# One block per hop, window numbers packed in a word, the head mask as a product over five rows

## The diff under test

- The three blocks of a hop become one. The left matrices are made at its start, in the tile loop's own PSUM banks; the closing arithmetic stands at its end.
- The first tail indices are copied at the very start of the block, ahead of the left matrices.
- The last states are loaded by two queues, SyncE's (13 windows) and ScalarE's (12), and their addresses are read into registers before the wait for the last state store. The squares are shared between VectorE and ScalarE, and the normalized rows are made by one factor. The table for the next hop is stored at the end of the block, in two parts.
- The head mask of a tile is no longer made by VectorE (`masks`) and added by four bf16 matmuls. One bf16 matmul over five rows gives -BIG times the square of (node - head), with the squares split in two bf16 parts. The five rows of each tile are prepared once after the counting stage, stored to HBM, and loaded by one more DMA per tile; their counterpart `head_sq` is made in the sorting stage.
- The two window numbers of a tile are packed in one word; SyncE reads it once and takes the numbers out by shift and mask.
- The bound of free semaphores under which a clearing block is put in is 64 instead of 45.

The core of the diff:

```diff
-    FEW = 45
+    FEW = 64
...
+            of_tile = window_row[:, :].rearrange("p (t u) -> p t u", u=HS)
+            for u in range(1, HS):
+                c.link(nc.vector.scalar_tensor_tensor(of_tile[:, :, 0], of_tile[:, :, u], 32.0 ** u, of_tile[:, :, 0], ALU.mult, ALU.add))
+            c.link(nc.vector.tensor_copy(k.windows_of[:, :], of_tile[:, :, 0]))
...
+            c.link(nc.vector.tensor_scalar(k.head_sq[:, :], sq_sum[:, :], -BIG, None, ALU.mult))
...
+            for r, (row, made) in enumerate(((0, 1), (0, 1), (1, 2), (2, 3), (3, 4))):
+                sp.wait_ge(head_rows_ready, made)
+                sp.dma_start(d.head_rows[r, 0:full * P, :].rearrange("(g c) l -> c g l", c=P), head_rows[row][:, 0:full, :]).then_inc(tables_out, 16)
...
+            nc.vector.memset(head_rows[0][:, :, :], 1.0).then_inc(head_rows_ready, 1)
+            c.add(nc.vector.tensor_tensor(square_i[:, :, :], head_at[:, :, :], head_at[:, :, :], ALU.mult))
+            nc.vector.tensor_copy(head_rows[1][:, :, :], head_at[:, :, :]).then_inc(head_rows_ready, 1)
+            dve.wait_ge(dve_step, c.base + c.n)
+            for n, keep in enumerate((255 << 8, 255)):
+                c.link(nc.vector.tensor_scalar(square_part[:, :, :], square_i[:, :, :], keep, None, ALU.bitwise_and))
+                nc.vector.tensor_copy(head_rows[2 + n][:, :, :], square_part[:, :, :]).then_inc(head_rows_ready, 1)
+                dve.wait_ge(head_rows_ready, 3 + n)
...
-def hop_left(nc, k, d, qw, nodes, aggT, table, scale):
...
-def hop_edges(nc, d, k, kw, rel_hi_mid, rel_lo, table, result):
+def hop_edges(nc, d, k, qw, kw, rel_hi_mid, rel_lo, table, nodes, cols, result, scale_x, again):
...
+            sp.dma_start(d.left[W, :, :], k.zeros[:, :]).then_inc(left_out, 16)
+            for w0, w1 in ((0, 4), (4, 12), (12, W)):
+                sp.wait_ge(leftT_ready, -(-w1 // 4))
+                sp.dma_start(d.left[w0:w1, :, :].rearrange("w f n -> f w n"),
+                             leftT[:, w0 * P:w1 * P].rearrange("f (w n) -> f w n", n=P)).then_inc(left_out, 16)
+
             def load(s):
                 b = s.slot(6)
                 since(sp, hot_ready, s, 6)
                 sp.dma_start(kinds[b][:, :],
                              type_rows[bass.ds(s.t, 1), :].rearrange("s x -> (s x)").partition_broadcast(P)).then_inc(loads_in[b], 16)
                 since(sp, logits_ready, s, 6)
+                sp.dma_start(head_row[b][:, :], head_rows[:, bass.ds(s.t, 1), :].rearrange("r s x -> r (s x)")).then_inc(loads_in[b], 16)
+                if not s.at_least(1):
+                    sp.wait_ge(left_out, 64)
+                word = sp.value_load(k.windows_of[0:1, bass.ds(s.t, 1)], min_val=0, max_val=32 ** HS - 1)
                 for u in range(HS):
-                    w = sp.value_load(k.window_of[0:1, bass.ds(s.t * HS + u, 1)], min_val=0, max_val=W)
+                    w = (word >> (5 * u)) & 31
                     sp.dma_start(left[b][:, u, :], d.left[bass.ds(w, 1), :, :].rearrange("s p f -> p (s f)")).then_inc(loads_in[b], 16)
...
+            at = [sp.value_load(k.sub_last[0:1, w:w + 1], min_val=0, max_val=NU - 1) for w in range(HALF_W)]
             for b in range(3):
                 sp.wait_ge(state_out[b], 16 * ((NT + 2 - b) // 3))
+            for w in range(HALF_W):
+                sp.dma_start(st[:, w, :], d.state[bass.ds(at[w], 1), :, :].rearrange("u p f -> p (u f)")).then_inc(st_in[0], 16)
+            if again:
+                for n, (w0, w1) in enumerate(((0, HALF_W), (HALF_W, W))):
+                    sp.wait_ge(rows_ready, n + 1)
+                    sp.dma_start(table[w0:w1, :, :].rearrange("w p f -> p w f"),
+                                 result[:, w0 * P:w1 * P].rearrange("p (w f) -> p w f", f=D)).then_inc(table_out, 16)
+                sp.wait_ge(table_out, 32)
...
+            for g in range(G):
+                for w in range(4 * g, min(4 * g + 4, W)):
+                    mm = nc.tensor.transpose(banks[g][:, (w % 4) * P:(w % 4 + 1) * P], nodes[:, w * P:(w + 1) * P], k.ident[:, :])
+                mm.then_inc(nodes_turned, 1)
+            for g, at in enumerate(node_groups):
+                pe.wait_ge(cols_ready, g + 1)
+                nc.tensor.matmul(banks[g][:, 0:at.stop - at.start], qw[:, :], cols[:, at], start=True, stop=True).then_inc(left_summed, 1)
+            pe.wait_ge(leftT_ready, G)
...
-                pe.wait_ge(loads_in[s.slot(6)], (s.uses(6) + 1) * 16 * (1 + HS))
-                pe.wait_ge(other_ready, s.t + 1)
+                pe.wait_ge(loads_in[s.slot(6)], (s.uses(6) + 1) * 16 * (2 + HS))
+                nc.tensor.matmul(ps[:, :], k.head_sq[:, :], head_row[s.slot(6)][:, :], start=True, stop=False, skip_group_check=True)
                 for u in range(HS):
                     at = slice(u * SG, (u + 1) * SG)
-                    nc.tensor.matmul(ps[:, at], left[s.slot(6)][:, u, :], right[s.slot(2)][:, at], start=True, stop=False,
-                                     skip_group_check=True)
-                    for j in range(u * SUB, (u + 1) * SUB):
-                        mm = nc.tensor.matmul(ps[:, j * P:(j + 1) * P], other[s.slot(3)][:, j, :], k.ident_neg[:, :], start=False,
-                                              stop=(j % SUB == SUB - 1), skip_group_check=True)
+                    mm = nc.tensor.matmul(ps[:, at], left[s.slot(6)][:, u, :], right[s.slot(2)][:, at], start=False, stop=(u == HS - 1),
+                                          skip_group_check=True)
                 mm.then_inc(logits_ready, 1)
...
+            nc.scalar.activation(one[:, :], k.ones[:, 0:1], ACT.Sqrt)
+            at = [act.value_load(k.sub_last[0:1, w:w + 1], min_val=0, max_val=NU - 1) for w in range(HALF_W, W)]
+            for b in range(3):
+                act.wait_ge(state_out[b], 16 * ((NT + 2 - b) // 3))
+            for w in range(HALF_W, W):
+                act.dma_start(st[:, w, :], d.state[bass.ds(at[w - HALF_W], 1), :, :].rearrange("u p f -> p (u f)")).then_inc(st_in[1], 16)
+            act.wait_ge(st_in[1], 16 * (W - HALF_W))
+            for w in range(HALF_W, W):
+                nc.scalar.activation(spare[:, w - HALF_W, :], st[:, w, 0:D], ACT.Square, accum_out=total[:, w:w + 1]).then_inc(squares_ready, 1)
+            act.wait_ge(squares_ready, W - HALF_W)
+            act.wait_ge(total_ready, 1)
+            nc.scalar.activation(root[:, :], total[:, :], ACT.Sqrt).then_inc(root_ready, 1)
+            act.wait_ge(part_ready, 1)
+            for w in range(HALF_W + 3, W):
+                nc.scalar.activation(result[:, w * P:(w + 1) * P], st[:, w, 0:D], ACT.Copy, scale=part_of[:, w:w + 1]).then_inc(squares_ready, 1)
...
+            def tails(s):
+                nc.vector.tensor_scalar(tail_at[s.slot(6)][:, :], k.tail_i[:, bass.ds(s.t * J, J)], 0, None,
+                                        ALU.bitwise_or).then_inc(tail_at_ready, 1)
+            for t in range(6):
+                tails(Step(0, t, B))
...
+            if scale_x is not None:
+                nc.vector.scalar_tensor_tensor(k.x[:, :], k.x[:, :], scale_x, nodes[:, :], ALU.mult, ALU.add)
+            for g, at in enumerate(node_groups):
+                dve.wait_ge(left_summed, g + 1)
+                nc.vector.tensor_copy(leftT[:, at], banks[g][:, 0:at.stop - at.start]).then_inc(leftT_ready, 1)
...
-            def masks(s):
-                since(dve, logits_ready, s, 3)
-                nc.vector.tensor_tensor(other[s.slot(3)][:, :, :], bc(k.node[:, None, :], [P, J, P]),
-                                        bc(k.head_b[:, bass.ds(s.t * J, J), None], [P, J, P]), ALU.not_equal).then_inc(other_ready, 1)
...
+            dve.wait_ge(st_in[0], 16 * HALF_W)
+            head = st[:, 0:HALF_W, 0:D]
+            c.link(nc.vector.tensor_tensor(sq[:, :].rearrange("p (w f) -> p w f", f=D), head, head, ALU.mult))
+            nc.vector.tensor_reduce(total[:, 0:HALF_W], sq[:, :].rearrange("p (w f) -> p w f", f=D), AX.X, ALU.add).then_inc(total_ready, 1)
+            dve.wait_ge(st_in[1], 16 * (W - HALF_W))
+            c.link(nc.vector.tensor_scalar(part_of[:, :], st[:, :, D], 0.5, None, ALU.max))
+            c.link(nc.vector.tensor_tensor(part_of[:, :], part_of[:, :], cn[:, :], ALU.mult))
+            c.link(nc.vector.reciprocal(part_of[:, :], part_of[:, :]))
             dve.wait_ge(root_ready, 1)
+            c.link(nc.vector.tensor_tensor(root[:, :], root[:, :], part_of[:, :], ALU.mult))
+            c.link(nc.vector.tensor_scalar(root[:, :], root[:, :], 1e-12, None, ALU.max))
+            c.link(nc.vector.reciprocal(root[:, :], root[:, :]))
+            nc.vector.tensor_tensor(part_of[:, :], part_of[:, :], root[:, :], ALU.mult).then_inc(part_ready, 1)
+            dve.wait_ge(part_ready, 1)
+            for w0, w1 in ((0, HALF_W), (HALF_W, HALF_W + 3)):
+                y3 = result[:, w0 * P:w1 * P].rearrange("p (w f) -> p w f", f=D)
+                if w0:
```

(98 more changed lines are left out.)

60 lines of the change are left out of this document (15 added, 45 removed).

## The computation

```python
def _L3_gnn_ref(entity_emb, edge_emb, q_w, k_w, edge_index, edge_type, mess_dropout):
    head = edge_index[0]
    tail = edge_index[1]
    rel = edge_emb[edge_type]
    agg = entity_emb
    out = jnp.zeros_like(entity_emb)
    for _ in range(N_HOPS):                      # 3
        h = agg[head]
        t = agg[tail]
        left = h @ q_w
        right = jnp.tanh(rel * t @ k_w)
        att = jnp.sum(left * right, axis=1)
        seg_max = jax.ops.segment_max(att, head, num_segments=n)
        e = jnp.exp(att - seg_max[head])
        seg_sum = jax.ops.segment_sum(e, head, num_segments=n)
        w = e / seg_sum[head]
        msg = w[:, None] * rel * t
        summed = jax.ops.segment_sum(msg, head, num_segments=n)
        agg = summed / jnp.maximum(cnt, 1.0)[:, None]
        agg = agg / jnp.maximum(jnp.linalg.norm(agg, axis=1, keepdims=True), 1e-12)
        out = out + agg + entity_emb
    return out
```

## Baseline

| what | before |
|---|---|
| median of three runs | 7987.94 us |
| the profiled execution, its own time | 7994.06 us |
| its span in the trace | 7992.3 us |
| PE busy | 5131.7 us (64%) |
| DVE busy | 4560.6 us (57%) |
| ACT busy | 2833.6 us (35%) |
| POOL busy | 3418.1 us (43%) |
| first and last gather of the hops start at | 4375.5 us, 7871.9 us |

### One profiled run, no edit

The page is one execution under the profiler, slowest core; times in us unless marked ns, Lnnn a source line. Parts: engine busy times, 40 slices in busy tenths (PEclk is TensorE's granted clock), DMA queues, the critical chain, the costliest instruction groups (busy, mean ns, idle before and its releaser), DMA issues. The chain is left out here.

```text
span 7992.3 us, 127058 instructions
## 1 busy us (share of the span) xinstructions
PE 5131.7 (64%) x29726; PEld 3381.5 (42%) x29726; DVE 4560.6 (57%) x10204; ACT 2833.6 (35%) x5441; POOL 3418.1 (43%) x3810
## 2 busy tenths in 40 slices
PE   8200006665350187867886888885888885888884
PEld 4000002222330033323443766664676664676663
DVE  9200007776549998972002666664666664666665
ACT  0000004443232286850001444442444442444442
POOL 2777760010100000000000777773777773777773
PEclk9555558888675599988998999997999997999997
DMA  0000001111963221225775666565666565566564
GB/s 16 2 2 2 2 14 56 58 58 70 411 237 136 80 72 55 65 73 190 259 257 170 129 128 127 128 128 89 127 128 128 127 129 89 127 128 127 130 128 69
DMA packets 703320, 889.54 MB, mean 111 GB/s; under 512 B 119873, under 2 KB 600749, under 8 KB 683885
## 3 DMA queue, kind: packets, MB, share of 16 engines
q1 hardware_dynamic: 573245, 597.09, 27.8%
q0 software_dynamic: 129968, 291.21, 14.6%
HBM read 655.16 MB, written 340.02 MB: 125 GB/s over the span
## 5 line engine op out<-in xcount | busy, mean ns | idle before, releaser
L1694 POOL DMA_INDIRECT hop_tail_rows<-nodes,hop_tail_at x2568 | 2509.1, 977 | 3070.2 <-DVE hop_tail_at L1873 2300.1
L331 POOL DMA_INDIRECT slots<-sort_rec,sort_pos_i x806 | 776.3, 963 | 377.9 <-issue 245.2
L1842 DVE TENSOR_TENSOR hop_rt<-hop_tail_rows,hop_ps_rel 128x512 f32<-128x512 f32 x642 | 441.7, 688 | 792.5 <-DMA hop_tail_rows<-nodes,hop_tail_at 763.8
L1734 PEld LDWEIGHTS hop_ps_sum<-hop_rt,hop_exT 128*128 128x128 f32 x5136 | 685.5, 194 | 330.4 <-issue 314.5
L1774 ACT COPY hop_rtT<-hop_ps_rtT 128x512 f32<-128x512 f32 x642 | 375.8, 585 | 1200.6 <-PE hop_ps_rtT L1704 1176.5
L1747 PE MATMUL hop_ps_logit<-hop_right,hop_left 128*128 128x256 f32 x2568 | 769.2, 394 | 0.0
L1786 ACT ACTIVATE hop_ex<-hop_ps_logit,hop_neg_max 128x256 f32<-128x256 f32 x1284 | 538.8, 471 | 580.9 <-DVE hop_neg_max L1831 564.5
L1727 PE MATMUL hop_ps_right<-hop_rtT,graph_kw 128*128 128x512 f32 x1284 | 738.0, 658 | 0.7 <-ACT hop_rtT L1774 0.7
L1704 PE MATMUL hop_ps_rtT<-all_ident,hop_rt 128*128 128x128 f32 x2568 | 420.2, 287 | 428.0 <-DVE hop_rt L1842 424.9
L1734 PE MATMUL hop_ps_sum<-hop_rt,hop_exT 128*128 128x129 f32 x5136 | 687.6, 277 | 6.1 <-ACT hop_exT L1779 6.1
L1208 PE MATMUL asum_ps<-asum_e_all,asum_lhs 128*99 128x416 f32 (+3 forms) x1600 | 575.3, 503 | 152.9 <-DVE asum_e_all L1171 152.9
(11 more groups left out here) (370 smaller groups left out, 9622.0 us busy)
## 6 DMA issues: line engine op xcount, KB each, us to landing
cum<-count_cum POOLq DMA_DIRECT2D x368, 391.0 KB
agg_cnt<-cnt SPq DMA_DIRECT2D x75, 1562.5 KB, 8.4
state<-hop_state SPq DMA_DIRECT2D x642, 129.0 KB
hop_kinds<-type_rows SPq DMA_DIRECT2D x642, 128.0 KB
hop_left<-left SPq DMA_DIRECT2D x1284, 64.0 KB
split_cum<-cum SPq DMA_DIRECT2D x25, 1955.0 KB
hop_tail_rows<-nodes,hop_tail_at POOLq DMA_INDIRECT x2568
cntT<-split_cntT POOLq DMA_DIRECT2D x25, 1600.0 KB, 14.7
```

Source lines behind the costliest of these rows:

```text
L331: pool.indirect_dma_start(d.slots, bass.IndirectOffsetOnAxis(ap=pos_i[:, j:j + 1], axis=0), rec[:, j, :].bitcast(I32), None).then_inc(scat ...
L1694: pool.indirect_dma_start(tail_rows[b][:, j, :], None, table_rows, bass.IndirectOffsetOnAxis(ap=tail_at[b][:, j:j + 1], axis=0)).then_inc( ...
L1734: mm = nc.tensor.matmul(ps_sum[s.slot(SUMS)][:, u // 2, (u % 2) * MW:(u % 2 + 1) * MW], exT[s.slot(2)][:, j * P:(j + 1) * P], rt[s.slot(6) ...
L1842: nc.vector.tensor_tensor(rt[s.slot(6)][:, :, 0:D], tail_rows[s.slot(6)][:, :, :], ps_rel[:, :].rearrange("p (j f) -> p j f", f=D), ALU.mu ...
```

## Forecast, written ahead of the run

GpSimd issuing gathers was taken to bound the hops. Loop 20, boundaries 76, start 18 and end 25, less 10 for the extra tables, sum to 129 us, so 7859 us, with a range of 7790 to 7915 us.

## Measured

Faster: a run takes 2.2% less time than it did.

The changed kernel took 7817.57 us (median of four executions, 7812.33 to 7820.99 us) against 7991.33 us for the kernel before, timed beside it: a ratio of 0.9781 with a 95% interval of 0.9764 to 0.9798, or 174 us less. The profiled execution took 7820.99 us.

A forecast was written before the change was run, and what follows sets the result against it.

The forecast's parts named there:

- What bounds the loop: Inside a hop: GpSimd issuing gathers never rests, 5.13 us a tile, 642 times; TensorE, VectorE and ScalarE have slack.
- The loop's gain: Tile loop: VectorE operations stretch gathers by some 0.1 ms over 2568 gathers; 20 us counted as gained, kinds mask staying.
- The boundaries between hops: Between hops: GpSimd stands about 66 us instead of 104, with 15 us for loads and 10 us for arithmetic; 38 us twice.
- Start and end: First hop starts gathers some 18 us earlier, last ends some 25 us earlier; extra tables behind counting cost about 10 us.
- The way to a slower kernel: SyncE's queue, with a fifth DMA and register arithmetic per tile: at 5.5 us a tile, about 8120 us; slower 0.03.

## Looking back

### Why the prediction was right in its range, and where it was off

The kernel went from 7991 to 7818 us. Two parts share the gain about equally. One is that an operation of VectorE, the mask comparison, no longer holds up the gathers that GpSimd issues: leaving out this comparison alone in the kernel before took 81.5 us off. The other is all the rest of the change, above all that the three blocks of a hop became one, with the last states loaded over two queues: with the comparison put back into the changed kernel, its output unused, a gain of 1.07% is left (a ratio of 0.9893), 86 us of 8012 (89 us by the medians). In the traces of the two kernels the rest lies where GpSimd stands: 60.1 us less at the two boundaries between hops, 27.0 us less behind the last gather, 12.9 us less ahead of the first.

**What bounds the loop: right.** The forecast said that GpSimd, at 4 gathers per tile of 512 slots, is never idle inside a hop, and that TensorE and VectorE have slack. It holds after the change too: 80 gathers of 945 ns and 0.3 us of issue between them fill 100 us. Adding 437 us of VectorE work, with one operand read from PSUM, left the time at 7825 us. TensorE's slack is smaller than the share over the whole span suggests: of the 600 us from 5700 to 6300 us it was busy for 530 us before and for 565 us after, so it stands close behind GpSimd.

**The loop's gain: the mis-sized term.** The forecast saw that the mean gather of 977 to 984 ns lies above the undisturbed 944, put the total at some 0.1 ms, and then gave only 20 us of it to the removed comparison, because "the kinds mask stays and probably causes most of it". It measured 73 us in the two traces and 81.5 us with the comparison alone left out of the kernel before. The kinds mask causes little: with it in place and the comparison gone, gathers take 946 ns on average. The comparison (bf16, two tensors out of SBUF) and the kinds mask ran one right behind the other, so 9 in 10 of the long gathers overlapped both, and the overlap could not say which one did it. The end times could have: in the trace of the kernel before 365 of the 2568 gathers are long and end 0.81 to 0.83 us after the end of the comparison, 83 us above 0.944 us each in all; 39 end so after the kinds mask, and they are 3 us. In the changed kernel 77 end so after the kinds mask, 5 us in all.

**What about the comparison holds a gather.** Doubling the product of each tile with its second operand in PSUM cost nothing (gathers of 947 ns); with that operand in SBUF and all else equal, it cost 119.6 us (993 ns). So it is not VectorE's time, and bf16 operands are not needed for it: for this float32 product it is the second tensor read from SBUF. Two tensors are not the only thing that holds a gather, though. The kinds mask reads one bf16 tensor from SBUF and holds gathers in the same way; it costs little because it lasts 0.35 us where the comparison lasts 0.69 us. So whether the comparison holds by its second tensor alone is carried over from the product, and was not tried on the comparison itself. The Trainium skill, "SBUF — State Buffer", section "Who interferes with whom", states that a VectorE instruction with two SBUF inputs contends with a GpSimd instruction that reads SBUF, through a shared read interface; these two runs agree, 947 against 993 ns for gathers that read their row numbers from SBUF. That this read is what is held was argued from the page and not isolated here.

**The boundaries between hops: right in mechanism, a little too high.** Forecast were 38 us for each of the two, measured 33.9 and 26.2 us. The loads and the arithmetic came as estimated (16.4 us against 15, 8.8 us against 10). Two things were off. At the first boundary the last tiles drained 5.5 us later; this part was 31.7 us in the one trace and 37.2 us in the other, lay between 37 and 41 us in five of the other traces of this kernel and its variants and at 38.6 us in the kernel before without its comparison, and no run explains it. And the clearing of ended semaphores moved: the kernel before spent 6 us on it at the first boundary and none at the second, while the changed kernel clears 96 of them at the second, from 6646.7 to 6652.4 us. That is why the wait for the last states fell by 21.6 us at the first boundary but by 15.7 us at the second, and why 12 us instead of 6 lie between the last arithmetic of the second boundary and the next block.

A further cost shows in the gathers and not in the 33.9 and 26.2 us. The update of x, in which VectorE computes on two SBUF tensors for 3.48 us, now runs beside the first gathers of a hop. The first gather of the second hop begins 0.13 us after it and takes 4.18 us, until 0.83 us after the update's end at 5506.37 us; in the third hop the first gather begins 0.12 us before the update and keeps its 0.94 us, and the second takes 3.17 us. Together this costs 5.5 us and comes from the fusion itself.

**Start and end: near.** For the start of the first hop less the added tables 8 us were forecast and 12.9 us measured. From the load of the relation stage to the first gather it is 19.5 us less (36.1 us before, 16.6 us after), but that stage begins 6.6 us later. These 6.6 us hold the added tables, forecast at 10 us, and 3.7 us more of semaphore clearing (9.6 us in two blocks, where the kernel before spends 5.9 us in one). The term is known only roughly: up to this stage the kernel before and the kernel before without its comparison run the same program, and the stage began at 4339.4 us in the trace of the one and at 4344.4 us in that of the other. For the end 25 us were forecast and 27.0 us measured, 20 us of it in the wait for the last states, which held 4.9 us of semaphore clearing before and none after.

**The way to a slower kernel did not come.** SyncE was feared to need 5.5 us a tile. It issues its loads of a tile in 3.0 us at the start of the first hop, where nothing holds it back (two kinds loads follow each other at 4379.91 and 4382.89 us), with 0.4 us for the state's store later, and GpSimd waits for nothing of it.

In sum 129 us were forecast and 173 us lay between the two traces: the gathers gave 53 us more, the boundaries 16 us less, and start and end 7 us more. The total was 44 us short, nearly all of it from the mis-sized loop term.

**What stays open.** An operation that holds gathers cost 31 ns a gather in the kernel before (977 less 946), 37 ns as the comparison put back into the changed kernel (985 less 948), 46 ns as the product from SBUF (993 less 947). The traces show how: 365, 382 and 465 of the 2568 gathers were held, by 0.23, 0.26 and 0.25 us on average. Why more gathers of one kernel than of another begin during the operation, no run explains. Nor was the gain of the single block taken apart further than the second queue, which is worth 38.8 us.

### What to carry to other kernels

When GpSimd's DMA issue bounds a loop, look at the length of single gathers and not only at its busy share; an operation of VectorE that reads two tensors from SBUF beside it is not free even if VectorE idles, and moving one operand to PSUM or the work to TensorE takes the cost away. To find the culprit among operations that always run together, compare end times instead of overlaps. Fusing stages lets work of one run beside the start of the next; look at what that holds up. An address read placed ahead of a wait is only hidden if its queue has nothing else in front of it: here sharing reads and loads between two engines was worth 12.9 us a hop, while the reads left on SyncE still took 0.58 us each after its last store.

### What the runs showed of the hardware that was not expected

A gather is held only at its beginning. In the second hop of the kernel before (timeline of GpSimd and VectorE, 5580 to 6660 us), 130 of 842 gathers took longer than 0.97 us, and 141 gathers in which the comparison began more than 0.12 us after their own start took 0.94 us on average. In the same stretch the changed kernel has 22 long gathers of 801, with the added product from PSUM it is 4 of 801, and with the one from SBUF 149 of 831. The Trainium skill, "SBUF — State Buffer", section "🔬 SBUF: two separate sides", has whichever instruction starts first keep the shared pair for its whole length; for these gathers the trace shows otherwise, since a comparison that starts inside a gather keeps its usual 0.69 us and the gather its 0.94 us, and the measurement decides. The kinds mask behaves otherwise in this direction: 56 times in the changed kernel it began 0.4 to 0.7 us into a gather, and it then took 0.44 us on average and up to 0.59 us, while the gather kept its 0.94 us.

The few gathers of the changed kernel that are still long begin 0.09 to 0.19 us after the kinds mask (one bf16 tensor from SBUF, 0.35 us) has begun, take up to 1.07 us, and end 0.81 to 0.82 us after it, like those that the comparison held. They sum to about 2 us in that hop. One of them:

```profile
5598.72 0.35 DVE L1928 TENSOR_SCALAR hop_hotT<-hop_kinds,all_kind_f 128x512 bf16<-128x512 bf16 x1
5598.83 1.07 POOL L1721 DMA_INDIRECT hop_tail_rows<-nodes,hop_tail_at  x1 [0.30 <-issue]
```

Reading one number from SBUF into a register costs SyncE 0.58 us, about as much as issuing a DMA (6.97 us for 13, 0.54 us each). In the kernel before 25 of each, in turn, took 26.93 us of the first boundary.

Clearing semaphores one by one costs SyncE 0.06 us each: 96 of them took 5.7 us, and every engine waits for the block that does it.
